# Modulation products in 32-column strips: a transformer block chain on one Trainium2 core

### Which function is being tuned?

```
# block 0
ada = silu(c @ ada1_w + ada1_b) @ ada2_w + ada2_b        # ada2_w: 256 x 1536
shift_msa, scale_msa, gate_msa, shift_mlp, scale_mlp, gate_mlp = split(ada, 6, axis=1)
attn_out = attention(x, node_mask, qkv_w, proj_w, proj_b)
x = x + gate_msa * modulate(layernorm(attn_out), shift_msa, scale_msa)
x = x + gate_mlp * modulate(layernorm(mlp(x)), shift_mlp, scale_mlp)
# block 1
emb = silu(c) @ ada_w + ada_b                            # ada_w: 256 x 1536
shift, scale, gate (twice) = split(emb, 6)
x = x + gate_msa * ssm(ln(x) * (1 + scale_msa) + shift_msa)
x = x + gate_mlp * ff(ln(x) * (1 + scale_mlp) + shift_mlp)
```

### What does the change do?

For each of the two second products, the roles of the operands are swapped. The weights of the array are now silu, padded with zeros to 32 columns, and the matrix moves through, 384 columns at a time. Four column groups of 384 go to four strips of 32 PSUM partitions, so a product is 4 strips x 2 pieces of 128 inputs, eight matmuls. Batches are then on partitions and features on columns. A new step `adaC/n` on ScalarE copies the bank (128 x 384) to SBUF, a new step `adaT/n` on TensorE transposes it in three 128 x 128 pieces into a bank of its own, and `adaE/n` reads two columns of each 32 there. Two memsets on VectorE clear the padded tiles. The silu tiles and the copy lie in a part of `vec` that isn't loaded until later. `ada/n` is one step in place of four.

```diff
@@ -59,7 +59,9 @@
 PACKED = H // 4
-ADA_PARTS, UPB_PARTS = 4, 3
+ADA_STRIPS = P // STRIP
+ADA_COLS = 6 * C // ADA_STRIPS
+UPB_PARTS = 3
 EARLY = {("qhi", 0, 1): 0, ("khi", 0, 1): 1}
@@ -72,14 +74,14 @@
...
-    ada/0/0 ld/ssm1 in/fc1 split/proj pklo/0 qhi/1/0 wlo/k pkhi/1 s1/0/0/0 qlo/1/0 ld/ff1 s1/0/0/1 k/0/1 max/0/0/0/0 qst/1/0 pk/2
+    ada/0/0 adaC/0 ld/ssm1 in/fc1 split/proj pklo/0 qhi/1/0 wlo/k pkhi/1 s1/0/0/0 qlo/1/0 ld/ff1 s1/0/0/1 k/0/1 max/0/0/0/0 qst/1/0 pk/2
...
@@ -206,7 +208,7 @@
         return last_of(("xlo", step[1], 0), ("xlo", step[1], 1))
-    return {"ada1": ("silu",), "ada": ("adaE",) + step[1:2], "rT": ("rE",) + step[1:], "upb": ("upbs",)}[kind]
+    return {"ada1": ("silu",), "ada": ("adaC",) + step[1:2], "adaT": ("adaE",) + step[1:], "rT": ("rE",) + step[1:], "upb": ("upbs",)}[kind]
 
@@ -240,7 +242,7 @@
             free[what].append((thing, step))
-        if kind in TAKES and step not in EARLY and not (kind in ("pv", "dn", "ada", "upb") and step[-1] > 0):
+        if kind in TAKES and step not in EARLY and not (kind in ("pv", "dn", "upb") and step[-1] > 0):
             what, number = TAKES[kind]
@@ -301,8 +303,6 @@
     column = sb("p_column", [P, COLS])
-    silu0 = sb("p_silu0", [P, KC, B])
-    silu1 = sb("p_silu1", [P, KC, B])
     modulation = sb("p_modulation", [P, 6, KC, B])
@@ -340,6 +340,9 @@
     mod_rows = vec[0:B * 4 * KC, 1, 0:2, 0:P]
+
+    silu0, silu1 = [vec[:, 1, n, P:P + KC * STRIP].rearrange("p (k c) -> p k c", k=KC) for n in range(2)]
+    ada_sb = vec[:, 1, 2:8, :].rearrange("p r c -> p (r c)").rearrange("p (n c) -> p n c", n=2)[:, :, 0:ADA_COLS]
     xT_raw = [big_raw[:, c * KC * CH:(c + 1) * KC * CH].rearrange("p (k n) -> p k n", k=KC) for c in range(NCH)]
@@ -697,10 +701,11 @@
                 act.wait_ge(s_column, 16)
-                act.activation(silu1[:, :, :], condT, ACT.Silu).then_inc(s_silu, 1)
+                act.wait_ge(s_silu0, 2)
+                act.activation(silu1[:, :, 0:B], condT, ACT.Silu).then_inc(s_silu, 1)
                 act.wait_ge(s_ada1, 1)
                 for f in range(KC):
-                    act.activation(silu0[:, f, :], ps[:, TOOK["ada1",][0], f * B:(f + 1) * B], ACT.Silu, bias=column[:, COL_ADA1B + f:COL_ADA1B + f + 1])\
+                    act.activation(silu0[:, f, 0:B], ps[:, TOOK["ada1",][0], f * B:(f + 1) * B], ACT.Silu, bias=column[:, COL_ADA1B + f:COL_ADA1B + f + 1])\
                         .then_inc(s_silu, 1)
@@ -721,6 +726,10 @@
                         act.wait_ge(s_pw_lo, 2 * KC)
                     src = {"proj": proj_w, "fc1": fc1_w, "fc2": fc2_w, "ssm1": ssm_w1, "ff1": ff_w1}[name]
                     load_weights(act, RAW[name], src, s_raw[name])
+            elif kind == "adaC":
+                n = step[1]
+                act.wait_ge(s_ada_mm, upto("ada", n, 0))
+                act.activation(ada_sb[:, n, :], ps[:, TOOK["ada", n, 0][0], 0:ADA_COLS], ACT.Identity).then_inc(s_ada_sb, 1)
             elif kind == "rE":
                 n = step[1]
                 act.wait_ge(s_rT, upto("rT", n))
@@ -912,13 +923,15 @@
                 n = step[1]
-                bias = column[:, COL_ADA + 6 * KC * n:COL_ADA + 6 * KC * (n + 1)].rearrange("p (r o) -> p r o", o=1).broadcast_to([P, 6 * KC, B])
-                dve.wait_ge(s_ada_mm, upto("ada", n, ADA_PARTS - 1))
+                bias = column[:, COL_ADA + 6 * KC * n:COL_ADA + 6 * KC * (n + 1)].rearrange("p (s t o) -> p s t o", s=ADA_STRIPS, o=1)\
+                    .broadcast_to([P, ADA_STRIPS, ADA_COLS // P, B])
+                dve.wait_ge(s_ada_T, upto("adaT", n))
                 dve.wait_ge(s_column, 16)
...
                     dve.wait_ge(s_ada, upto("adaE", 0))
-                dve.tensor_tensor(modulation[:, :, :, :].rearrange("p r k b -> p (r k) b"),
-                                  ps[:, TOOK["ada", n, 0][0], 0:6 * KC * B].rearrange("p (r b) -> p r b", b=B), bias, ALU.add).then_inc(s_ada_sum, 1)
+                dve.tensor_tensor(modulation[:, :, :, :].rearrange("p r k b -> p (r k) b").rearrange("p (s t) b -> p s t b", s=ADA_STRIPS),
+                                  ps[:, TOOK["adaT", n][0], 0:ADA_COLS].rearrange("p (t s c) -> p s t c", s=ADA_STRIPS, c=STRIP)[:, :, :, 0:B], bias, ALU.add)\
+                    .then_inc(s_ada_sum, 1)
                 dve.wait_ge(s_ada_sum, n + 1)
@@ -1084,17 +1097,22 @@
             elif kind == "ada":
-                _, n, i = step
-                if i == 0:
-                    pe.wait_ge(s_silu, 3)
-                    pe.wait_ge(s_ada_raw[n], 16)
-                    take(step)
-                dst = ps[:, TOOK["ada", n, 0][0], :]
-                for f in range(i * 6 * KC // ADA_PARTS, (i + 1) * 6 * KC // ADA_PARTS):
-                    for k in range(KC):
-                        last = pe.matmul(dst[:, f * B:(f + 1) * B], (ada2_raw, adb_raw)[n][:, k, f * P:(f + 1) * P], (silu0, silu1)[n][:, k, :],
-                                         start=k == 0, stop=k == KC - 1)
+                n = step[1]
+                pe.wait_ge(s_silu, 3)
+                pe.wait_ge(s_ada_raw[n], 16)
+                dst, = take(step)
+                for k in range(KC):
+                    for strip in range(ADA_STRIPS):
+                        last = pe.matmul(dst[STRIP * strip:STRIP * (strip + 1), 0:ADA_COLS], (silu0, silu1)[n][:, k, :],
+                                         (ada2_raw, adb_raw)[n][:, k, strip * ADA_COLS:(strip + 1) * ADA_COLS], start=k == 0, stop=k == KC - 1)
                 last.then_inc(s_ada_mm, 1)
+            elif kind == "adaT":
+                n = step[1]
+                pe.wait_ge(s_ada_sb, upto("adaC", n))
+                dst, = take(step)
+                for t in range(ADA_COLS // P):
+                    last = pe.transpose(dst[:, t * P:(t + 1) * P], ada_sb[:, n, t * P:(t + 1) * P], ident[:, :])
+                last.then_inc(s_ada_T, 1)
             elif kind == "rT":
```

More of the change, by code:

```diff
@@ L74 @@
     xlo/1/0 qhi/0/1 masks pq/1 pqhi/0 whi/v wlo/v qlo/0/1 pk/0 in/proj pqlo/0 qst/0/1 q/1/0 silu biashl pqhi/1 pk/1 pkhi/0 ld/fc1 pqlo/1
[L75 removed]
+    ada/0/0 adaC/0 ld/ssm1 in/fc1 split/proj pklo/0 qhi/1/0 wlo/k pkhi/1 s1/0/0/0 qlo/1/0 ld/ff1 s1/0/0/1 k/0/1 max/0/0/0/0 qst/1/0 pk/2
     max/0/0/0/1 khi/0/1 max/0/0/1/0 q/1/1 in/ff1 klo/0/1 qa/0/2 max/0/0/1/1 pk/3 pklo/1 in/ssm1 kst/0/1 qhi/1/1 split/fc1 s1/0/0/2 qlo/1/1
[L77 to L82 removed]
+    s1/0/0/3 adaT/0 pkhi/2 max/0/0/2/0 qst/1/1 max/0/0/2/1 v/0/0 max/0/0/3/0 pq/2 ld/adb max/0/0/3/1 qa/0/3 ld/xt0 in/adb vev/0/0 ld/fc2
+    pklo/2 v/0/1 ka/0/1 pqhi/2 pq/3 pqlo/2 pkhi/3 vev/0/1 pklo/3 s1/0/1/0 pqhi/3 ldxT/2 max/0/1/0/0 pqlo/3 split/ssm1 ld/ssm2
+    mT/0/0 s1/0/1/1 ld/ff2 max/0/1/0/1 adaE/0 rT/0 rE/0 mod/0 ld/xt1 in/ssm2 max/0/1/1/0 mhi/0/0 split/ff1 mlo/0/0 s1/0/1/2 in/xt0 max/0/1/1/1 md/0/0
+    s1/0/1/3 s1/0/2/0 max/0/1/2/0 ada/1/0 adaC/1 max/0/1/2/1 in/fc2 max/0/1/3/0 s1/0/2/1 xhi/2/0 adaT/1 xhi/2/1 max/0/1/3/1 xlo/2/0
+    adaE/1 max/0/2/0/0 xlo/2/1 max/0/2/0/1 mT/0/1 in/ff2 s1/0/2/2 mhi/0/1 max/0/2/1/0 s2/0/0/0/0 mlo/0/1 max/0/2/1/1
+    md/0/1 q/2/0 in/xt1 max/0/2/2/0 exp/0/0/0/0/0 split/fc2 vec/0 max/0/2/2/1 exp/0/0/0/0/1 s2/0/0/0/1 qhi/2/0 s1/0/2/3 s2/0/0/1/0
     exp/0/0/0/1/0 qlo/2/0 upb/0 exp/0/0/0/1/1 max/0/2/3/0 qst/2/0 s2/0/0/1/1 exp/0/0/1/0/0 max/0/2/3/1 s1/0/3/0 exp/0/0/1/0/1 pv/0/0/0
@@ L182 @@
          "oT": ("bank", 1), "O": ("bank", 1), "T1": ("bank", 1), "T2": ("bank", 1), "T3": ("bank", 1), "proj": ("bank", 1), "up": ("bank", 1),
-         "dn": ("bank", 1), "ada1": ("bank", 1), "ada": ("bank", 1), "rT": ("bank", 1), "upb": ("bank", 1),
+         "dn": ("bank", 1), "ada1": ("bank", 1), "ada": ("bank", 1), "adaT": ("bank", 1), "rT": ("bank", 1), "upb": ("bank", 1),
          "gelu": ("gelu", 1), "hh": ("hid", 1), "qhi": ("qk", 1), "khi": ("qk", 1), "ldxT": ("qk", 1),
```

17 lines of the change are left out of this document (7 added, 10 removed).

### Where does the old version spend its time?

How to read it: one execution, slowest core, us unless ns; L and a number is a source line. 1 busy time by engine, 2 the same in 40 slices (tenths; PEclk the granted TensorE clock), 3 DMA queues, 4 the chain that set the end, 5 groups by cost and what they waited for, 6 DMA issues and landing times. The chain is left out here.

```text
span 386.9 us, 7689 instructions
## 1 busy us (share of the span) xinstructions
PE 355.4 (92%) x2626; PEld 288.2 (75%) x2626; DVE 250.7 (65%) x565; ACT 231.6 (60%) x440; POOL 177.0 (46%) x185
## 2 busy tenths in 40 slices
...
PEclk9889755999999999999999999999999999999998
...
DMA packets 20183, 30.90 MB, mean 80 GB/s; under 512 B 1934, under 2 KB 12808, under 8 KB 20137
## 3 DMA queue, kind: packets, MB, share of 16 engines
...
...
## 5 line engine op out<-in xcount | busy, mean ns | idle before, releaser
L604 POOL TENSOR_TENSOR p_hid<-p_gelu,p_hid 128x512 fp32r<-128x512 f32 x56 | 73.2, 1310 | 70.8 <-ACT p_hid L774 70.4
L879 DVE TENSOR_REDUCE p_nmax<-ps 128x2 f32<-128x512 f32 x128 | 82.4, 682 | 20.5 <-PE ps L1136 17.5
L743 ACT ACTIVATE p_probs<-ps 128x512 f32<-128x512 f32 x128 | 68.5, 602 | 15.9 <-PE ps L1148 14.0
L622 POOL TENSOR_TENSOR x_all<-x_all,p_vec 128x512 f32<-128x512 f32 x32 | 41.1, 1296 | 44.6 <-DMA p_vec<-pmod_dram 20.6
L1008 PE MATMUL ps<-p_fc_hi,p_hid 128*128 128x256 f32 x256 | 52.8, 289 | 0.7 <-POOL p_hid L604 0.7
L765 ACT ACTIVATE p_gelu<-ps,p_column 128x256 f32<-128x256 f32 x64 | 26.8, 469 | 29.0 <-PE ps L1008 27.8
L1008 PEld LDWEIGHTS ps<-p_fc_hi,p_hid 128*128 128x128 f32 x256 | 41.5, 188 | 3.1 <-POOL p_hid L604 1.1
L1008 PE MATMUL ps<-p_m_hi,p_fc_hi 128*128 128x256 f32 x128 | 36.8, 287 | 0.1
L774 ACT ACTIVATE p_hid<-p_gelu 128x512 fp32r<-128x512 f32 x56 | 35.2, 632 | 2.0 <-PE ps L1008 0.5
L765 ACT ACTIVATE p_gelu<-ps,p_upb_mod 128x256 f32<-128x256 f32 x48 | 20.1, 471 | 26.7 <-PE ps L1008 26.6
L1008 PE MATMUL ps<-p_fc_lo,p_hid 128*128 128x256 f32 x128 | 36.0, 281 | 0.0
...
## 6 DMA issues: line engine op xcount, KB each, us to landing
...
```

Source lines behind the costliest of these rows:

```text
L604: pool.tensor_tensor(hid[:, TOOK[of][0], 1, :], gelu_out[:, TOOK[("gelu",) + step[1:]][0], :], hid[:, TOOK[of][0], 0, :].bitcast(F32), ALU ...
L622: pool.tensor_tensor(tiles(m, h), tiles(m, h), vec[:, m // NCH, SHIFT[L], :].rearrange("p (o c) -> p o c", o=1).broadcast_to([P, 2, C]), A ...
L743: act.activation(probs[:, kt, 2 * p + e, :], ps[:, TOOK["s2", a, g, kt, p][e], :], ACT.Exp, scale=SCALE).then_inc(s_exp, 1)
L879: dve.tensor_reduce(nmax[:, u % 2, e, 0, at:at + 2], ps[:, TOOK["s1", a, g, j][e], :].rearrange("p (t n) -> p t n", t=2), axis=AX.X, op=AL ...
```

### How fast was the old version?

| | us |
|---|---|
| median of 3 runs | 389.43 |
| lowest and highest | 389.39, 389.55 |
| span of the profiled execution | 386.9 |
| TensorE busy in it | 355.4 (92%) |
| VectorE busy | 250.7 (65%) |
| ScalarE busy | 231.6 (60%) |
| GpSimd busy | 177.0 (46%) |

### What was expected?

DMA queues were taken to bind before 49 us and TensorE at half clock after; `q/2/0` starting 4.2 us earlier, passed on in full, gave 389.4 - 4.2 = 385.2 us, range 383.0 to 387.8.

### Did it help?

The edit saved 0.63% of the run time.

The changed kernel takes 387.54 us (median of 20 executions) where the kernel before, run beside it, takes 389.62. The ratio of the two is 0.9937, 95% interval 0.9912 to 0.9962: 2.5 us faster, between 1.5 and 3.4; the two medians lie 2.1 us apart. (Ratios here leave out executions far above a kernel's fastest; medians and counts are of all, so the two can differ.) The forecast was 385.2, range 383.0 to 387.8. The profiled execution took 388.18 us with a span of 386.4, half a microsecond under the 386.9 of before, so it shows where time went and also where it came back.

A forecast was written before the change was run, and what follows sets the result against it.

The forecast's parts named there:

- What bounds the kernel, and what is removed: DMA queues bind before 49 us, TensorE at half clock after; `ada/0`'s 7.2 us count nothing, `ada/1` frees at most 10.6.
- The added products: On TensorE, `ada/1` in strips takes 2.7 us, between 1.5 and 4.0; its three transposes some 0.8 at half clock.
- The drain at the change of shape: On TensorE around `ada/1`, changing tiling mode costs nothing by the profile row; the skill's rule implied a few tenths of a us.
- The block on ScalarE: `adaC/0` delays `qhi/1/0`, the store of q and two loads by some 3.6 us; `s1/0/2/0` moves only +0.2, to 49.3.
- The early `adaE/0` and `mod/0`: Between 42 and 45 us they delay `s1/0/1/2` some 2 us and `md/0/0` some 1.5, covered by TensorE's wait.
- The path to `q/2/0`: From 49.3 us, `adaE/1` on VectorE ends at 56.9 and two maxima follow; `q/2/0` starts at 58.2, 4.2 us earlier.
- my second rival: VectorE's `adaE/1` copies wait for GpSimd's cast of fc2; `q/2/0` at 60.0, gain 2.4 us, 387.0 us; 20 in 100.
- Passed on in full: From `upb/0` on, order and bank takeovers stay the same, so the whole 4.2 us gained at `q/2/0` reaches the end.
- The base of the sum: Profiled span 386.9 us against a median of 389.43; the 2.5 us outside the span don't change.

The follow-up runs named there:

- the first copy later: Changed kernel with the copy `adaC/0` moved on ScalarE behind `qhi/1/0` and the load of ff1; 386.27 us, ratio 0.9933 to the kernel before.
- the second copy later: Changed kernel with the copy `adaC/1` moved on ScalarE behind `xhi/2/0` and `xhi/2/1`; ratio 0.9895 to the kernel before.
- the second ratio: The changed kernel run again, unchanged, against the kernel before; 388.61 us, ratio 0.9952.

### Why was the prediction right in its sign and too large in its size?

- **What bounds the kernel, and what is removed:** right. The wait before 49 took all of `ada/0` (4.42 us in place of 2.28; 5.40 with `ada/0` alone in strips), and the gain is that of `ada/1`.
- **The added products:** 2.7 us put, 2.79 measured; at full clock 1.50, which is the lower bound. The 2.7 doesn't follow from the terms named for it: half clock and three quarters of the columns of 2 x 0.99 us make 3.0, and something was to be added. That it came so close is luck. Transposes 0.8 put, 0.87 measured; copy 0.5 put, 0.49 measured.
- **The drain at the change of shape:** the scores behind the strips start at 52.47, 0.07 before the strips' modelled end (52.54), so the row decided rightly against what the Trainium skill, page "TensorEngine Tiling (Array Packing)", Key Properties, made me weigh.
- **The block on ScalarE:** `qhi/1/0` 24.43 (25 put), the store 25.78 (26.5), `qhi/1/1` 31.92 (32), anchor 49.03 (49.3). Right in this profile; that the block costs nothing isn't shown (the first copy later, above). From one profile to the next the anchor lies anywhere from 45.6 to 51.9, which I hadn't seen from one trace.
- **The early `adaE/0` and `mod/0`, covered by the wait:** covered in the changed kernel. But I wrote that `md/0/0` is wanted only after 56 and stopped there. It can be used 1.5 to 1.7 us after the large loads are through, and is the next bound once the copies don't wait.
- **The path to `q/2/0`:** this step failed. `xhi/2` came at 52.99 and the second `xlo` ended at 56.19, as put (53.3, 56.5). I let the rest of `adaE/1` through behind the second `xlo`. The group has one copy more than gaps: the first two took both `xlo`, and the third met the cast, which started 0.06 us before it. `q/2/0` at 59.73, 2.65 us earlier, is the 60.0 and the 2.4 of my second rival. The kernel with the second copy later shows the cause: with GpSimd idle the copies take 0.17 us each. That the ratio's 2.5 us match the 2.4 as well is in part luck (next point). Its condition ("the cast can start then") was written down; its chance of 20 in 100 was too low, since the large loads, fc2 among them, were through at about 55.5 and the cast followed `xlo` at once.
- **Passed on in full:** false in the profiled execution. Of 2.65 us at `q/2/0`, 0.62 are left at the fifth evacuation of attention outputs (98.44 against 99.06) and 0.5 at the end, the clock having come back late. Over many executions 2.5 us are kept, or 1.9 by the second ratio (0.9952). By the two groups of mean clock above, the medians differ by 2.0 us in the higher (387.7 and 385.7) and 0.3 in the lower (390.0 and 389.7); the rest of the gain is that more executions of the changed kernel lie in the higher, 19 of 32 against 31 of 88. Why they do isn't known.
- **The base of the sum:** I took 2.5 us outside the span. In the executions of before that were timed beside the changed kernels they are 1.7 (388.46 with a span of 386.8); the 2.5 compared the profiled execution with the median of others.
